# Four rooms for scores in the last score stage, an earlier reload of the ternary weights, and a rearranged start, handover and end

**Profiler page.** The page is one execution under the profiler, slowest core; times in us unless marked ns, Lnnn a source line. Parts: engine busy times, 40 slices in busy tenths (PEclk is TensorE's granted clock), DMA queues, the critical chain, the costliest instruction groups (busy, mean ns, idle before and its releaser), DMA issues.

```text
span 942.3 us, 15067 instructions; the slowest of 8 cores (937.3 to 942.3 us)
## 1 busy us (share of the span) xinstructions
PE 918.7 (97%) x4569; PEld 449.1 (48%) x4635; DVE 567.6 (60%) x909; ACT 311.3 (33%) x477; POOL 286.7 (30%) x306
## 2 busy tenths in 40 slices
PE   7999999999999998989999999999999999999998
PEld 6754444444444445434444444444444444444443
DVE  6676686979785676555545545546456466456433
ACT  4645554343433344333133133133133132132110
POOL 5111131313132222541232333334334344244220
PEclk9999999999999999989999999999999999999999
DMA  8599998999787559999979989999988978987332
GB/s 268 207 242 212 258 303 225 292 218 278 171 210 176 159 150 266 267 266 226 243 209 233 225 221 231 187 261 218 237 224 233 249 196 236 235 204 198 103 81 75
DMA packets 254478, 204.78 MB, mean 217 GB/s; under 512 B 161984, under 2 KB 225856, under 8 KB 252352
## 3 DMA queue, kind: packets, MB, share of 16 engines
q1 hardware_dynamic: 183328, 109.44, 50.4%
q10 hardware_dynamic: 60032, 58.72, 23.9%
q0 software_dynamic: 11040, 35.66, 11.0%
HBM read 111.22 MB, written 53.48 MB: 175 GB/s over the span
## 4 chain that ended last, share of the span: by engine, by line
PE 89%; DMA 5%; SPq 3%; issue 2%; DVE 1%; ACT 1%; DVEq 0%; ACTq 0%
PE pb L1153 44%; PE pb L994 21%; PE pb L1065 11%; PE pb L977 11%; DMA eB<-escr 3%; SPq L361 1%; DMA xe<-x 1%; DMA ln1T<-lnb 1%; SPq L1232 1%; PE pb L1050 0%; PE pb L1041 0%; PE pb L955 0%; DVE lnb L471 0%; DVE ln L694 0%; ACT fT L792 0%
## 5 line engine op out<-in xcount | busy, mean ns | idle before, releaser
L1153 PE MATMUL pb<-f,pTa 128*128 128x512 bf16 x999 | 229.9, 382 | 1.9 <-ACT er L814 0.7
L994 PE MATMUL pb<-fT 128*128 128x512 bf16 (+3 forms) x1152 | 231.0, 361 | 0.3 <-ACT fT L792 0.3
L1153 PE MATMUL pb<-f,pTb 128*128 128x512 bf16 x1005 | 227.1, 379 | 1.0
L994 PEld LDWEIGHTS pb<-fT 128*128 128x128 bf16 x1152 | 110.2, 98 | 116.8 <-issue 0.5
L671 DVE SCALAR_TENSOR_TENSOR o<-pb,st,xres 128x512 f32<-128x512 f32 x64 | 48.1, 751 | 190.2 <-PE pb L1153 179.9
L1153 PEld LDWEIGHTS pb<-f,pTa 128*128 128x128 bf16 x1024 | 100.8, 100 | 117.8 <-issue 3.8
L1153 PEld LDWEIGHTS pb<-f,pTb 128*128 128x128 bf16 x1024 | 100.3, 99 | 117.1
L393 POOL DMA_DIRECT2D escr<-er x128 | 70.1, 549 | 230.9 <-ACT er L814 160.1
L1065 PE MATMUL pb<-wqT,ln2T 128*128 128x512 bf16 x502 | 114.7, 379 | 0.5
L977 PE MATMUL pb<-ln1T,WT 128*128 128x512 bf16 (+1 forms) x628 | 111.9, 335 | 2.3 <-DMA ln1T<-lnb 0.7
L419 POOL TENSOR_TENSOR acc<-pTb 128x1792 f32<-128x1792 bf16 (+7 forms) x15 | 50.7, 3382 | 194.9 <-ACT pTb L855 191.4
(11 more groups left out here) (85 smaller groups left out, 530.8 us busy)
## 6 DMA issues: line engine op xcount, KB each, us to landing
escr<-er POOLq DMA_DIRECT2D x105, 256.0 KB, 5.4
out<-outb SPq DMA_DIRECT2D x31, 512.0 KB, 5.6
xres<-x SPq DMA_DIRECT2D x30, 512.0 KB, 8.2
xb<-x SPq DMA_DIRECT2D x27, 512.0 KB, 5.8
fst<-ft SPq DMA_DIRECT2D x16, 512.0 KB, 6.2
wst<-wt SPq DMA_DIRECT2D x8, 512.0 KB, 12.7
escr<-eB POOLq DMA_DIRECT2D x15, 256.0 KB, 2.4
eB<-escr ACTq DMA_DIRECT2D x2, 1856.0 KB, 22.3
```

The costliest lines, as they stand in the source:

```text
L994: inst = eng.matmul(bk[:, 0:n].rearrange("p (a x) -> p a x", x=P), fT4[:, I, h, :], fT4[:, 4 * cc:4 * cc + n // P, h, :], start=(h == 0), ...
L1153: inst = eng.matmul(bank[2 * (t % 2) + nb][:, :], pT[t % 2][:, j * P:(j + 1) * P], f_sb[:, j * D + nb * 512:j * D + (nb + 1) * 512], start ...
```

**Starting point.**

| what | value |
|---|---|
| measured time | 943.85 us (942.66 to 944.77) |
| profiled execution, its time and the span of its slowest core | 944.22 us, 942.3 us |
| TensorE busy | 918.7 us, 97% |
| VectorE, ScalarE, GpSimd busy | 567.6, 311.3, 286.7 us |
| TensorE busy in 0 to 10, 10 to 20, 20 to 30 us | 10.00, 6.58, 9.48 us |
| TensorE busy in 360 to 380 us (handover) | 16.86 us |
| TensorE busy in 400 to 410 us | 6.41 us, granted clock 0.66 |
| TensorE busy in 410 to 420 us | 9.95 us, granted clock 1.00 |
| last TensorE instruction ends, last VectorE one starts | 939.0, 939.17 us |

**Task.**

```python
# x: (8, 4096, 1024) float32; W, wf: (1024, 1024)
def attn(x, W, b):
    f = einsum('bsd,hd->bsh', x, W) + b
    e = einsum('bih,bjh->bij', f, f) + clip(|i - j|, 0, 10) * 0.01
    return einsum('bij,bjh->bih', softmax(e, -1), f)
def ffn(x, wf):
    scale = max(mean(|wf|), 1e-5)
    return einsum('bsi,oi->bso', x, clip(round(wf / scale), -1, 1) * scale)
x = x + attn(layernorm(x), W, b)
x = x + ffn(layernorm(x), wf)
```

**Change tried.** It has these parts. (1) The 16 score groups of rows 29 and 28 use 4 ring rooms instead of 8, and the 4 rooms that lay over the projection weights are gone. (2) The ternary weights are loaded from DRAM right after the last projection instead of in step 1 of the last stage. (3) In the last stage `spread_negm(t + 3)` stands ahead of `copy_row` and `sub` of `t + 2` on VectorE. (4) The folds 8 and 9 stand at positions 10 and 15 of the first product of step 0 instead of 2 and 6, and step 0 waits for all but the last two score copies. (5) The opening order of loads, transposes and projections is changed. (6) The second half of the last output tile is computed, finished and stored in two quarters. (7) The reads for the absolute sum in chunk 3 stand at other score groups.

```diff
--- before.py
+++ after.py
@@ -32,8 +32,8 @@
 UNITS += [list(range(4 * c, 4 * c + 4)) for c in range(2, NCH)]
 UNITS_OF = [[0, 1], [2, 3]] + [[c + 2] for c in range(2, NCH)]
 
-PSEQ = [(0, 0), (0, 1), (0, 2), (0, 3), (1, 0), (1, 1), (1, 2), (1, 3)]
-PSEQ += [(u, h) for h in range(4, NH) for u in (0, 1)]
+PSEQ = [(0, 0), (0, 1), (1, 0), (1, 1)]
+PSEQ += [(u, h) for h in range(2, NH) for u in (0, 1)]
 PSEQ += [(u, h) for u in range(2, len(UNITS)) for h in range(NH)]
 PIDX = {g: i for i, g in enumerate(PSEQ)}
 
@@ -52,11 +52,10 @@
 
 
 
-
 N_EARLY = N_SC - len(score_groups(NCH - 1))
 SLOT = [(i + 4) % 8 for i in range(N_EARLY)]
 SLOT += [12 + cc for cc in range(NCH)] + [20 + cc for cc in range(NCH)]
-SLOT += [(8, 9, 10, 11, 0, 1, 2, 3)[i % 8] for i in range(2 * NCH)]
+SLOT += [i % 4 for i in range(2 * NCH)]
 USES = [SLOT[:i].count(SLOT[i]) for i in range(N_SC)]
 OLDER = [max((k for k in range(i) if SLOT[k] == SLOT[i]), default=None)
          for i in range(N_SC)]
@@ -113,7 +112,7 @@
 N_FDMA = 32
 F_AT = {c: spread(list(F_DMA[c]), c) for c in F_DMA}
 F_AT[7] = {(31, 0): range(24, 32)}
-ABS_AT = {2: spread([0, 1, 2], 2), 3: spread([3, 4, 5, 6, 7], 3)}
+ABS_AT = {2: spread([0, 1, 2], 2), 3: {score_groups(3)[i]: [3 + j] for j, i in enumerate((1, 4, 7, 10, 12))}}
 SCALE_AT = score_groups(4)[0]
 TOTAL_AT = score_groups(4)[2]
 Q_AT = {4: spread([0, 1, 2], 4), 5: spread([3, 4, 5], 5), 6: spread([6, 7], 6)}
@@ -189,8 +188,7 @@
                  for i in range(4)]
         ering += [at(chunk_room(7) + i * 2 * KiB, 512, F32, f"er{4 + i}")
                   for i in range(4)]
-        ering += [at(R_WT + i * 2 * KiB, 512, F32, f"er{8 + i}")
-                  for i in range(4)]
+        ering += [None] * 4
         fband2 = at(R_ER, BWID, F32, "band2")
 
 
@@ -258,7 +256,7 @@
         d_res = [sem(f"d_res{i}") for i in range(2)]
         d_rs0 = [sem(f"d_rs0{i}") for i in range(2)]
         d_out = [sem(f"d_out{i}") for i in range(2)]
-        d_last = [sem(f"d_last{i}") for i in range(2)]
+        d_last = [sem(f"d_last{i}") for i in range(3)]
         d_pt = [sem(f"d_pt{i}") for i in range(2)]
         d_l2 = [sem(f"d_l2{i}") for i in range(2)]
 
@@ -716,6 +714,8 @@
             for t in range(1, NST):
                 out1_half(t - 1, 1)
                 ln2_stats(t - 1, 1)
+                if t + 3 < NST:
+                    spread_negm(t + 3)
                 if t + 2 < NST:
                     copy_row(t + 2)
                     sub(t + 2)
@@ -726,16 +726,22 @@
                 if 2 <= t < LAST:
                     final(t - 2, 0)
                     final(t - 2, 1)
-                if t + 3 < NST:
-                    spread_negm(t + 3)
             out1_half(LAST, 1)
             ln2_stats(LAST, 1)
             final(LAST - 2, 0)
             ln2_apply(LAST)
             final(LAST - 2, 1)
-            for t in (LAST - 1, LAST):
-                final(t, 0)
-                final(t, 1)
+            final(LAST - 1, 0)
+            final(LAST - 1, 1)
+            final(LAST, 0)
+            for q in range(2):
+                c0 = 512 + q * 256
+                eng.wait_ge(p_ff, half_no(LAST, 1) + q)
+                eng.scalar_tensor_tensor(
+                    outb[LAST % 2][:, c0:c0 + 256],
+                    bank[5 if q else 3][:, 0:256], col(SCALE),
+                    out1[LAST % 3][:, c0:c0 + 256], ALU.mult,
+                    ALU.add).then_inc(v_fin, 1)
 
 
         def scalar_program(eng):
@@ -862,15 +868,13 @@
             pack_out("x", 1)
             project(0, 0)
             rstd(2)
-            project(0, 1)
             rstd(3)
             pack_out("x", 2)
-            project(0, 2)
             pack_out("x", 3)
-            project(0, 3)
-            for h in range(4):
-                project(1, h)
-            for h in range(4, NH):
+            project(0, 1)
+            project(1, 0)
+            project(1, 1)
+            for h in range(2, NH):
                 project(0, h)
                 if h == 6:
                     rstd(5)
@@ -1061,6 +1065,8 @@
                         eng.wait_ge(d_wq, 16)
                     else:
                         eng.wait_ge(v_fin, half_no(t - 1, nb))
+                    if (t, nb) == (LAST, 1):
+                        break
                     for c in range(NH):
                         inst = eng.matmul(
                             bank[4 + nb][:, :],
@@ -1070,6 +1076,19 @@
                         if c == NH - 1:
                             inst.then_inc(p_ff, 1)
 
+            def second_last():
+
+                for q in range(2):
+                    for c in range(NH):
+                        inst = eng.matmul(
+                            bank[5 if q else 3][:, 0:256],
+                            ln2T[LAST % 2][:, c * P:(c + 1) * P],
+                            wqT[:, c * D + 512 + q * 256:
+                                c * D + 768 + q * 256],
+                            start=(c == 0), stop=(c == NH - 1))
+                        if c == NH - 1:
+                            inst.then_inc(p_ff, 1)
+
             eng.wait_ge(v_id, 1)
             warm(20)
             pack("x", 0)
@@ -1077,14 +1096,12 @@
             pack("x", 1)
             warm(4)
             project(0, 0)
+            pack("x", 2)
+            pack("x", 3)
             project(0, 1)
-            pack("x", 2)
-            project(0, 2)
-            pack("x", 3)
-            project(0, 3)
-            for h in range(4):
-                project(1, h)
-            for h in range(4, NH):
+            project(1, 0)
+            project(1, 1)
+            for h in range(2, NH):
                 project(0, h)
                 project(1, h)
             s0 = score_groups(0)
@@ -1125,15 +1142,15 @@
                     if t >= 2:
                         eng.wait_ge(v_o1, half_no(t - 2, nb))
                     elif t == 0 and nb == 0:
-                        eng.wait_ge(a_er, N_SC)
+                        eng.wait_ge(a_er, N_SC - 2)
                         eng.wait_ge(d_f, 16 * N_FDMA)
                     if nb == 0 and t >= 1:
                         eng.wait_ge(a_col, t)
                     for pos, j in enumerate(order):
                         if t == 0:
-                            if (nb, pos) == (0, 2):
+                            if (nb, pos) == (0, 10):
                                 fold(8, 24, 28, (28, 6))
-                            if (nb, pos) == (0, 6):
+                            if (nb, pos) == (0, 15):
                                 fold(9, 28, 30, (29, 7))
                             if (nb, pos) == (0, 16):
                                 negm_rows(1)
@@ -1163,6 +1180,7 @@
             pack("o", 31)
             second(LAST - 1)
             second(LAST)
+            second_last()
 
 
         def sync_program(eng):
@@ -1257,10 +1275,9 @@
             x_load(1)
             w_load(0)
             eng.dma_start(b_sb[:, :], b_d[:, :]).then_inc(d_b, 16)
-            w_load(1)
             x_load(2)
             x_load(3)
-            for h in range(2, NH):
+            for h in range(1, NH):
                 w_load(h)
             for s in range(4, 12):
                 x_load(s)
@@ -1274,6 +1291,11 @@
                 if c == 1:
                     ft_load(0)
                     ft_load(1)
+                if c == NCH - 1:
+                    for k in range(2):
+                        eng.wait_ge(d_qs[k], two_no(NH - 2 + k))
+                    eng.wait_ge(p_fT, len(PSEQ))
+                    eng.dma_start(wqT[:, :], wq_d[:, :]).then_inc(d_wq, 16)
                 for g in score_groups(c):
                     for k in F_AT.get(c, {}).get(g, []):
                         f_trans(k)
@@ -1290,12 +1312,6 @@
             for t in range(NST):
                 if 2 <= t + 1 < NST:
                     ptrans(t + 1)
-                if t == 1:
-                    for k in range(2):
-                        eng.wait_ge(d_qs[k], two_no(NH - 2 + k))
-                    for i in newest(N_SC - 1):
-                        eng.wait_ge(d_er[SLOT[i]], er_no(i))
-                    eng.dma_start(wqT[:, :], wq_d[:, :]).then_inc(d_wq, 16)
                 if 2 <= t + 1 < NST:
                     res_load(t + 1)
                 if t >= 1:
@@ -1304,16 +1320,15 @@
                     out_store(t - 2)
             out_store(LAST - 1)
             I = ORD[LAST]
-            for nb in range(2):
-                eng.wait_ge(v_fin, half_no(LAST, nb))
+            for k, (a, b) in enumerate(((0, 512), (512, 768), (768, D))):
+                eng.wait_ge(v_fin, half_no(LAST, 0) + k)
                 eng.dma_start(
-                    out_d[I * P:(I + 1) * P, nb * 512:(nb + 1) * 512],
-                    outb[LAST % 2][:, nb * 512:(nb + 1) * 512]).then_inc(
-                        d_last[nb], 16)
+                    out_d[I * P:(I + 1) * P, a:b],
+                    outb[LAST % 2][:, a:b]).then_inc(d_last[k], 16)
```

(4 more changed lines are left out.)

**After the run.** New time over old: 1.0151, so slower.

The changed kernel took 956.69 us (median of 4 runs, 956.40 to 959.42) against 943.25 us of the kernel before in the same comparison: a ratio of 1.0151, 95% interval 1.0122 to 1.0181. It is slower by 1.5%, some 13 to 14 us.

What follows compares the result with a forecast made beforehand. TensorE, busy 918.7 of 942.3 us, was taken as the bound, so only its idle stretches could give time back. The sum was 943.85 - 1.5 - 3 + 1 - 0.4 = about 940 us, range 935.5 to 945.0.

Steps and rivals of the forecast that it cites:

- the start: Opening: x tile 2 loaded ahead of the second weight block shrinks TensorE's 2.75 us wait for lnb; counted 1.5 us gain.
- the moved reload: Into the last stage: the 2048 KB, 15.5 us ternary weights' reload no longer runs beside the chain; estimated 3 us gain.
- the four rooms: Score stage: copies wait for stores, falling behind about 1 us a round over three rounds, mostly absorbed; 1 us cost.
- the tail: Kernel end: last subtraction 256 wide instead of 512, and its store half as large; 0.4 us gain.
- the chain: Handover: t = 3 column load (395.12), subtraction, normalization, transpose landing at 412.06; only then t = 0's second product.
- The handover: Scores to last stage: later folds remove 1.50 us waits, earlier spread most of a 4.50 us wait; not added up.
- The way to the other side: Scores: slow stores make last copies over 10 us late, TensorE stalls, lower clock, 947 us; slower by over 0.2%: 0.16.

**Why the prediction was wrong.**

It said 940 us, a gain of some 4 us, from a sum of -1.5 us for the start, -3 us for the moved reload, +1 us for the four rooms and -0.4 us for the tail. The time was 956.7, a loss of 1.5%.

**The main cause, which the sum left out.** The change issues the 2 MB reload of the ternary weights on SyncE's queue directly ahead of the last eight DMA transposes of f, and behind a wait for the last projection. ScalarE's exp of row 31, the first row of the last stage, waits for those transposes, and the last copies of scores out of PSUM stand behind that exp. On four of eight cores of the profiled execution the transposes came too late. On the slowest, core 5, ScalarE waited 14.0 us for them. TensorE then stood 11.3 us in the scores, as no PSUM bank came free, and its granted clock was lower in that stretch and the next:

```profile
340.00:360.00 20.00, 12.30 (x62) 6.02 (x60) 5.79 (x11) 2.61 (x5) 2.16 (x4) 0.91 1.10 159
360.00:380.00 20.00, 14.90 (x78) 7.91 (x79) 13.10 (x24) 10.35 (x11) 4.29 (x8) 0.83 0.78 176
```

These are two stretches of core 5 after; a row shows the busy time of TensorE, its loads, VectorE, ScalarE and GpSimd, then the granted clock, the DMA share and GB/s. The same core in the kernel before:

```profile
340.00:360.00 20.00, 20.00 (x103) 10.23 (x102) 16.45 (x32) 11.11 (x13) 5.93 (x11) 1.00 0.75 184
360.00:380.00 20.00, 17.55 (x115) 9.98 (x114) 10.33 (x29) 7.90 (x11) 3.53 (x7) 0.91 0.96 265
```

With only the transfer moved behind the transposes, and all waits left where they were, the ratio to the kernel before went from 1.0151 to 0.9988. With the four rooms and the early reload alone, on the kernel before, it was 1.0128; with the four rooms alone it was 1.0015. The cause is shown: the transfer's place ahead of the transposes.

**"What shortens the chain is the ternary weights' reload that no longer runs beside it", 3 us.** This is the step that failed. It looked at what the reload stops doing where it stood, and not at what comes behind it where it goes, which it priced at nothing. The trace of before had the answer: the transposes of f are issued from 289 us on, so four of the last eight are issued by 300 us, during the last projection; the other four, from 309 us on, land in a median of 4.1 us on core 5, and the exp of row 31 starts at 343. The change sends all eight from 308 to 311 us on, beside a store about every 1.7 us and behind 2 MB.

The gain of 3 us is not shown either. On core 2, whose rows the prediction read, the second product of step 0 does come earlier, at 407.44 us after and 412.32 before, as its column load is no longer late. On core 4, where the load was in time before too, it is 406.82 and 407.40. But nothing shows that the reload had made the load late: with the four rooms alone, and the reload still in step 1, no core waited for it. With all other parts of the change in place, the ratio was 1.0015 with the reload in step 1 and 1.0008 with it early but behind the transposes, which is 0.7 us and within the intervals.

**The handover was read from one core.** At the passage from the scores to the last stage the prediction built its chain on a column load that came late, a 4.50 us wait of TensorE for the spread maxima and a transpose that landed at 412.06 us. The slowest core of before, core 2, had those. Only one other core had a wait for the spread, of 0.9 us, and six had none. No core of the changed kernel waits for the spread. That could bring nothing on cores that never waited: in the execution that was read, core 2 had a span of 942.3 us and the next slowest 940.1, so 2.2 us was the most that this core could give back to the time.

**The four rooms, +1 us.** The mechanism was right, copies of scores that wait for their stores when the scores of rows 29 and 28 go through 4 rooms instead of 8. The cost is not contradicted: with the four rooms alone the kernel took 1.0015 of the time before (0.9996 to 1.0033), which is 1.4 us, in the middle of an interval that includes none. The working under it was too small: it had copies fall behind by 1 us a round over three rounds, and they waited 5.8 to 12.7 us in all. At most 3 us of that reached the end, so most of it hid, as forecast. That a lag sized too small still gave a cost near 1 us is luck.

**The start, 1.5 us.** The prediction expected that an earlier load of x tile 2 would shorten the wait of TensorE for its normalized tile. No gain is seen. The longest such wait of a core was 2.2 to 3.5 us before and is 2.3 to 2.9 after. The load was not what the tile waited for. The start of core 5 after, ScalarE:

```profile
16.26 0.48 ACT L798 ACTIVATE fT<-pb,bsb 128x256 bf16<-128x256 f32 x1 [1.87 <-PE pb L981]
16.64 0.29 ACT L756 ACTIVATE st<-st 128x1 f32<-128x1 f32 x1
```

The standard deviation of tile 2 is computed at 16.64 us, behind the eviction of the first projection (16.26) in ScalarE's order, though its statistics were ready at 13.7. In the kernel before the statistics were ready at 15.0 on this core and the standard deviation came at 16.56, behind the same eviction. So the load did come earlier, and it can't help before that order is changed.

**The tail, 0.4 us.** The prediction expected this from a last VectorE instruction and a last store of half the size. Right in mechanism. From the end of TensorE's last transposes to the end of the last VectorE instruction it was 939.92 - 932.09 = 7.83 us before and 952.19 - 944.68 = 7.51 after. From there to the end of the span it is 2.61 instead of 2.38 us, so 0.1 us is left.

**The way to the other side.** The prediction's strongest rival was that "stores behind the transposes take so long that the last copies come over 10 us late", that TensorE stalls and starts again at a lower clock, with 947 us. Late copies, a stall and a lower clock are the form that the loss took. But the cause named was slow stores; with the four rooms alone TensorE did not stall in the scores, only at the first product, for 3.9 to 7.1 us. And ScalarE waited for stores about as long in the changed kernel (7.2 to 12.6 us) as with its reload put back into step 1 (8.1 to 11.8 us), where TensorE did not stall in the scores either. What stood ahead of the score copies on ScalarE, the exp and its wait for the transposes, was not looked at.

The Trainium skill, in "DMA: Bandwidth & Descriptors", section "Issuing engines are not separate DMA queues", says that transfers started by the scalar, sync and gpsimd engines end up on the same 16 DMA engines and interleave. The trace agrees: on core 5 GpSimd's 15 stores of 256 KB from 308 to 338 us went from 2.3 to 10.8 us to landing, in a change that put more on SyncE's queue there and not on GpSimd's.

**What to carry to other kernels.**

Before a transfer is moved earlier on a queue, list what stands behind it on that queue at the new place and who needs it first: here the reload was wanted some 100 us later, and the transposes behind it some 33 us later, by an engine whose other work stood behind them. Where the metric is the slowest of several cores, look at the wait on all of them before it is put in a sum: one that only the slowest core has may be chance, and one that half of the cores get decides the time. A saving in room (here four rooms that free the weights' place, with a cost of at most 3 us) can be cheap in itself, but what it permits has to be priced on its own.

**What the runs showed that was not expected.**

- The same eight transposes, behind the same 2 MB, took 23.5 to 27.8 us to issue on four cores and 33.8 to 43.0 on the other four. In this execution it was one of cores 0 and 1, 2 and 3, 4 and 5, 6 and 7 each that was slow. That is no rule: with the rooms and the reload alone the times were 30.9 and 37.0, 27.3 and 23.2, 44.6 and 27.0, 38.0 and 24.0 us, with no slow core among 2 and 3, and in another execution of the changed kernel cores 0 to 3 all had spans of 953.6 to 957.8 us. In the changed kernel, from 320 to 325 us, core 4 moved 231 GB/s and core 5 208, with a DMA share of 1.20 and 1.17; from 330 to 335 us it was 307 against 147, with 1.12 and 1.13. So the slow core's DMA engines were as busy and moved less. The Trainium skill, in "HBM Reference", section "Specifications (TRN2)", says that two NeuronCores share a domain's bandwidth of about 716 GB/s. The sums here, 439 and 454 GB/s, stay well below it, so that share alone does not explain the row. Why some cores are slow and others are not, and why a delay of some 10 us turns into 30, stays open.
- Once the transposes are behind, they stay behind: on core 5 the transposes issued after 329 us, when the reload had long landed, took 5.36, 6.67 and 6.03 us each to issue, and the last landed in 10.82. With the transfer behind them the median to landing was 4.3 us beside the same stores.
- The wait for the last projection alone made the kernel before slower by 0.46% (0.20 to 0.73), with no wait for a transpose of f on any core. Four cores there waited 5.3 to 9.6 us on VectorE for the column load of t = 3, and these were the four slowest (spans of 941.6 to 950.2 us, the others 936.7 to 939.5). In the changed kernel with the transfer behind the transposes, the same wait cost nothing (ratio 0.9988) and no core waited for that load; nor did one with the four rooms alone. Why the load is late in some kernels, and on some cores, stays open.
